# Clearing a scope's semaphores in ranges of consecutive numbers

### What is the reference?

```python
x = x + attn_a(layernorm(x), Wq, bq, Wk, bk, Wv, bv)      # 16 heads, groups of 32 tokens, half the heads shifted by 16
x = x + ffn(layernorm(x), Wg, Wu, Wd, Ga, Gb, Ua, Ub, Da, Db, Wr, temperature)
x = x + attn_b(layernorm(x), Wq, bq, Wkv, bkv, Wo, bo)    # rotary, 4 key heads, window of 64 and 16 meta tokens
x = x + ffn(layernorm(x), ...same weights...)
# ffn: a router weighs 8 experts for each token;
# out = sum over e of weight[e] * ((silu(x @ Wg[e]) * (x @ Wu[e])) @ Wd[e]), two experts with low-rank additions
```

### What was edited?

`free_sems` sorts the numbers of the scope's semaphores and issues one clear for each run of consecutive numbers. The semaphores are given back as before.

```diff
     def free_sems(self):
+
+        nums = sorted(sem.num for sem in self.sems)
+        first = 0
+        for n in range(1, len(nums) + 1):
+            if n == len(nums) or nums[n] != nums[n - 1] + 1:
+                self.nc.gpsimd.sem_clear(range(nums[first], nums[n - 1] + 1))
+                first = n
         for sem in self.sems:
-            self.nc.gpsimd.sem_clear(sem)
             self.nc.release_semaphore(sem)
```

### Where does the old version spend its time?

The page is one execution under the profiler, slowest core; times in us unless marked ns, Lnnn a source line. Parts: engine busy times, 40 slices in busy tenths (PEclk is TensorE's granted clock), DMA queues, the critical chain, the costliest instruction groups (busy, mean ns, idle before and its releaser), DMA issues. The chain is left out here.

```text
span 324.2 us, 7554 instructions; the slowest of 8 cores (307.4 to 324.2 us)
## 1 busy us (share of the span) xinstructions
PE 285.8 (88%) x2901; PEld 241.7 (75%) x2901; DVE 200.3 (62%) x536; ACT 118.9 (37%) x301; POOL 70.9 (22%) x106
## 2 busy tenths in 40 slices
PE   8889957499799999999999797898886999899991
PEld 3456745366799999999999454776656999899980
DVE  3535566475765548785456459789447666976551
ACT  1134553143233233223333375686232343333330
POOL 1205692670010000010222137554300100000000
PEclk9998877558888888888888999799998999999997
DMA  6960362003200000000000020100000000000000
GB/s 173 313 207 2 105 200 96 0 4 86 70 3 0 2 0 0 2 1 2 1 2 0 11 55 19 32 3 2 2 0 3 0 2 0 3 32 2 1 2 32
DMA packets 8443, 11.92 MB, mean 37 GB/s; under 512 B 1174, under 2 KB 4535, under 8 KB 8408
## 3 DMA queue, kind: packets, MB, share of 16 engines
q1 hardware_dynamic: 7644, 11.22, 11.6%
q10 hardware_dynamic: 764, 0.23, 0.3%
HBM read 10.00 MB, written 0.52 MB: 32 GB/s over the span
## 5 line engine op out<-in xcount | busy, mean ns | idle before, releaser
L924 ACT CAST f_mid_hi<-f_mid 128x256 fp32r<-128x256 f32 (+1 forms) x64 | 27.3, 426 | 69.0 <-DVE f_mid L994 69.0
L994 DVE TENSOR_TENSOR f_mid<-f_up_ps,f_silu 128x256 f32<-128x256 f32 (+1 forms) x64 | 28.7, 449 | 34.6 <-ACT f_silu L919 25.6
L1054 PE MATMUL f_out_ps<-keep_w_hi,f_mid_hi 128*128 128x256 f32 x144 | 43.4, 302 | 6.7 <-DVE f_mid_lo L1017 6.7
L1017 DVE TENSOR_TENSOR f_mid_lo<-f_mid,f_mid_hi 128x256 fp32r<-128x256 f32 (+1 forms) x64 | 28.9, 452 | 22.9 <-ACT f_mid_hi L924 22.4
L1054 PE MATMUL f_out_ps<-keep_w_lo,f_mid_hi 128*128 128x256 f32 x144 | 42.5, 295 | 0.0
L1054 PE MATMUL f_out_ps<-keep_w_hi,f_mid_lo 128*128 128x256 f32 x144 | 42.5, 295 | 0.0
L919 ACT ACTIVATE f_silu<-f_gate_ps 128x256 f32<-128x256 f32 (+1 forms) x64 | 25.8, 403 | 44.9 <-PE f_gate_ps L1054 44.7
L470 POOL TENSOR_TENSOR keep_w_lo<-aa_stage,keep_w_hi 128x512 fp32r<-128x512 f32 x24 | 30.3, 1300 | 30.9 <-ACT keep_w_hi L496 30.9
L974 DVE SCALAR_TENSOR_TENSOR keep_x<-f_out_ps,keep_w_fin,keep_x 128x256 f32<-128x256 f32 x72 | 33.8, 478 | 3.7 <-PE f_out_ps L1054 1.8
L1054 PEld LDWEIGHTS f_out_ps<-keep_w_hi,f_mid_hi 128*128 128x128 f32 x144 | 29.9, 207 | 8.3 <-DVE f_mid_lo L1017 6.1
L1054 PEld LDWEIGHTS f_out_ps<-keep_w_lo,f_mid_hi 128*128 128x128 f32 x144 | 29.9, 208 | 0.0
(11 more groups left out here) (230 smaller groups left out, 654.9 us busy)
## 6 DMA issues: line engine op xcount, KB each, us to landing
aa_stage<-in_pieces SPq DMA_DIRECT2D x8, 768.0 KB, 8.8
aa_wa<-in_wa SPq DMA_DIRECT2D x1, 768.0 KB, 8.3
out<-keep_x SPq DMA_DIRECT2D x4, 128.0 KB, 1.7
keep_x<-in_x SPq DMA_DIRECT2D x1, 384.0 KB, 4.4
aa_lowA<-in_lowA SPq DMA_DIRECT2D x1, 384.0 KB, 12.8
aa_lowB<-in_lowB SPq DMA_DIRECT2D x1, 384.0 KB, 14.5
ab_w<-in_wb SPq DMA_DIRECT2D x1, 384.0 KB, 3.4
at_vw<-ab_v SPq DMA_DIRECT2D x4, 96.0 KB, 2.2
```

What stands on the lines that cost most here:

```text
L924: act.copy(mid_hi[s % MIDS][:, cols], mid[k][:, cols]).then_inc(hi_done, 1)
L994: dve.tensor_tensor(mid[k][:, cols], up_ps[k][:, cols], silu[k][:, cols], ALU.mult).then_inc(mid_done, 1)
L1017: dve.tensor_tensor(mid_lo[s % MIDS][:, cols], mid[k][:, cols], mid_hi[s % MIDS][:, cols].bitcast(F32), ALU.subtract).then_inc(lo_done, 1)
L1054: ins = pe.matmul(out_ap, a, b, start=(n == 1), stop=(n == 3 * len(pairs)))
```

### How fast was the old version?

| | |
|---|---|
| time, median of 3 runs | 317.1 us (316.02 to 335.24) |
| span of the profiled execution, slowest core | 324.2 us (cores from 307.4 us), listed by its span alone |
| PE busy | 285.8 us (88%) |
| DVE busy | 200.3 us (62%) |
| ACT busy | 118.9 us (37%) |
| POOL (GpSimd) busy | 70.9 us (22%) |

### What was predicted before the run?

The prediction took the kernel as bound by the chain through TensorE in its stages, with clears acting only at four scope ends. 317.1 - 4.1 (end) - 0.2 (after the first experts) = 312.8 us, between 311.0 and 316.6.

### What happened to the run time?

Change in run time: -1.0%.

The changed kernel takes 314.0 us (median), the kernel before 316.96 us, over 20 runs each. The ratio is 0.9895, with a 95% interval of 0.9871 to 0.9919: 3.3 us less, between 2.6 and 4.1 us. In some executions of every kernel here the cores of one die or both have a lower granted TensorE clock and the time is some per cent longer; the ratios, and the times given for the other kernels, are of the rest. The forecast was 312.8 us, between 311.0 and 316.6 us.

What follows compares the result with a forecast made beforehand.

Steps and rivals of the forecast that it cites:

- The empty 4.7 us at the end are the clears: After the last output transfer lands, about 319.5 us, until 324.2 us nothing is recorded; GpSimd's 63 clears, 4.5 us, fill it.
- the gap in the middle: After the first experts, 2.1 us from the new stage's start to GpSimd's subtraction: 29 clears at 72 ns each.
- Some 5 instructions remain, at the price of one clear each, 0.4 us: At the program's end, ranges leave some 5 instructions costing one clear each: 4.5 less 0.4 is 4.1 us saved.
- GpSimd starts the second attention 1.7 us sooner, TensorE gains 0.2 us: After the first experts GpSimd begins 1.7 us sooner, but TensorE waits only 0.21 us for it: 0.2 us counted.
- The other two ends of scopes, after the first and the second attention, give nothing: 53 and 42 clears there are followed by long idle time of GpSimd, so no saving.
- A range worked off number by number would leave no gain: At the scopes' ends: if a range clear works through its numbers one by one, the saving shrinks to nothing.
- A lower granted clock in the last stage could make it slower: Second attention's shifted start lowers the last expert stage's clock: some 324 us; chance 0.02 of slower by over 2%.

### Why was the prediction right?

The main cause of the 3.3 us (ratio 0.9895) is that the kernel ends with GpSimd clearing 63 semaphores, and the time runs until the last is cleared. One by one they took 4.43 us, as 5 ranges 0.63 us: 3.80 us, inside the measured 2.6 to 4.1 us. With the ranges at the end alone the ratio was 0.986 (0.978 to 0.995); with the ranges everywhere but at the end it was 0.9993 (0.9945 to 1.0041), and no stage in the middle had changed its length by 0.1 us.

The steps, one by one:

- *The empty 4.7 us at the end are the clears.* Right. The forecast had the last transfer land at about 319.5 us. The first clear's record is at 319.74 us and the last ends with the span, at 324.17 us. The price of one, 72 ns from the gap in the middle, is 71 ns by the records. The Trainium skill's page "Perfetto Trace Analysis", section "DMA Instruction — HWDGE (DVE, Sync)", says that a transfer's row ends when the issuing engine is free and does not hold the movement of the data, and that the completion is signalled only behind the confirmed write. The trace agrees: the issue ended at 318.0 us and SyncE's wait for the transfer was over at 319.4 us. GpSimd's first clear follows 0.3 us later, behind the barrier of the engines. Whoever counted the tail from the end of that row would have put 1.7 us too much on the clears.
- *Some 5 instructions remain, at the price of one clear each, 0.4 us.* The number was right, the price was not: a range costs more the more numbers it has, and the 5 took 0.63 us. With the 63 clears at 4.43 us and not 4.5, this term is 3.80 us where 4.1 us was forecast.
- *GpSimd starts the second attention 1.7 us sooner, TensorE gains 0.2 us.* The first half was right, 1.6 us. The second half was too much: TensorE's load started 0.1 us sooner after ScalarE's cast, and nothing of it reached the end of the stage, which lasted 57.25 us before and 57.23 us after. The waits of GpSimd for ScalarE (0.81 us) and then for VectorE (5.09 us before, 6.63 us after) took the head start back. The forecast stopped at the first engine that waited and did not look for the next wait that ends at a fixed time.
- *The other two ends of scopes, after the first and the second attention, give nothing.* Right: the stages behind them, the first and the second experts, took 98.03 and 78.3 us with single clears and 98.03 and 78.2 us with ranges.
- *A range worked off number by number would leave no gain.* It did not come about, but half of it is true: a range's time does grow with its numbers, at about 6 ns each and not 71.
- *A lower granted clock in the last stage could make it slower.* No trace shows that the change does this: in the profile of the changed kernel with a span of 310.4 us the cores had 0.944 to 0.961, and the last stage took 78.2 us, where it took 78.3 us before.

The savings forecast were 4.1 us at the end and 0.2 us in the middle, 4.3 us in sum; as measured they are 3.8 us and nothing. The measured 3.3 us is below both, and its interval, 2.6 to 4.1 us, holds the 3.8 but not the 4.3. The half microsecond between 3.8 and 3.3 is within the uncertainty of the time, which the first attention alone can move by microseconds (70.1 to 78.2 us over the cores of the traces); no stretch of a trace shows it.

### What carries over to other kernels?

An instruction that the views leave out still costs its issue, here 71 ns, and 63 of them behind the last output are on the path by their place alone: ask of every engine what it still issues after the last transfer has landed. The same instructions between two stages (124 here) cost nothing, since the engine that issues them has idle time ahead of it; even where another engine visibly waits for them, follow that engine to its next wait before the time is counted. And read the effect of such a change from stretches with fixed ends, since the spans of two profiles can differ more by the granted clock (0.874 against 0.956 here) than by the change.

### What did the runs show of the hardware?

- A range clear's record lasts 46 ns for 3 numbers, 86 to 90 ns for 9 or 12, 129 ns for 17 and 330 ns for 53: roughly 6 ns a number, over a start of some 30 ns. A single clear's record lasts 44 ns. Behind either the next starts after another 26 or 27 ns, so single clears follow one another every 71 ns.
- The pace of single clears is steady, but for one long step. In the kernel before each of the 187 starts 70 to 76 ns after the one ahead of it in its group, on all 8 cores, but for the tenth behind the first attention, which starts 408 to 412 ns after. With ranges in the middle only, the 63 at the end took 4.73 us and not 4.43 us because the 56th started 362 ns after the 55th. With 126 clears at the end it was the 66th, 356 to 363 ns after the 65th. The long step stands at the same place on all cores of a trace. The runs do not show what makes it.
- In one execution, of the kernel with the end cleared twice, the steady step was 64 ns on all cores and in all four groups, and its 126 clears took 8.35 us; in the other execution of the same kernel it was 71 ns and they took 9.19 us. The runs do not show why.
- TensorE can be far slower than usual with no record of a throttled clock: in the execution with the span of 884.5 us the matmul of the experts' last product took 446 ns on one core, 530 ns on five and 688 ns on two, where the kernel before has 287 to 302 ns. GpSimd's 5 range clears took 0.63 us on every core, as ever.
